# Row maxima of a head attention unit in one tile of 48 columns: one transpose, a 48-row copy and four placings

**Trace summary.** The page is one execution under the profiler, slowest core; times in us unless marked ns, Lnnn a source line. Parts: engine busy times, 40 slices in busy tenths (PEclk is TensorE's granted clock), DMA queues, the critical chain, the costliest instruction groups (busy, mean ns, idle before and its releaser), DMA issues. The chain is left out here.

```text
span 2573.2 us, 44204 instructions
## 1 busy us (share of the span) xinstructions
PE 2466.7 (96%) x17038; PEld 1221.6 (47%) x17038; DVE 1765.0 (69%) x2997; ACT 1732.6 (67%) x3068; POOL 318.3 (12%) x498
## 2 busy tenths in 40 slices
PE   5999999999999999999999999999999999999986
PEld 2444444444444444444444444555565555556565
DVE  5888888888988888888889613344344444444465
ACT  1788888888888888888888834556555555454543
POOL 0100100101101001001000000111111111111121
PEclk6999999999999999999999999999999999999988
DMA  6221211302202212112111110000000000000000
GB/s 171 80 69 42 89 39 33 105 22 50 89 23 49 89 48 79 50 33 93 36 25 24 31 28 26 13 13 13 13 13 21 13 21 13 21 1 9 1 9 25
DMA packets 54289, 104.35 MB, mean 41 GB/s; under 512 B 8208, under 2 KB 29872, under 8 KB 51888
## 3 DMA queue, kind: packets, MB, share of 16 engines
q1 hardware_dynamic: 54080, 101.52, 13.8%
HBM read 56.90 MB, written 43.55 MB: 39 GB/s over the span
## 5 line engine op out<-in xcount | busy, mean ns | idle before, releaser
L413 ACT ACTIVATE prob<-pair 128x512 f32<-128x512 f32 x2048 | 1111.3, 595 | 230.0 <-PE pair L485 192.5
L323 DVE TENSOR_REDUCE blk_max<-pair 128x2 f32<-128x1024 f32 x512 | 626.1, 1223 | 167.8 <-PE pair L475 151.4
L498 PE MATMUL pair<-prob,v_pad 128*32 128x256 f32 x8192 | 655.0, 391 | 6.7 <-ACT prob L413 0.6
L326 DVE TENSOR_REDUCE blk_max<-pair 128x16 f32<-128x1024 f32 x512 | 621.5, 1214 | 0.0
L475 PE MATMUL pair<-k_stack,q_stack 34*128 34x512 f32 x2048 | 518.4, 463 | 24.1 <-DMA q_stack<-z_scr 12.7
L485 PE MATMUL pair<-q_stack,k_stack 34*128 34x512 f32 x2048 | 530.0, 453 | 0.2
L485 PEld LDWEIGHTS pair<-q_stack,k_stack 34*128 34x128 f32 x2048 | 239.8, 184 | 262.0 <-ACT prob L413 214.2
L475 PEld LDWEIGHTS pair<-k_stack,q_stack 34*128 34x128 f32 x2048 | 208.2, 186 | 256.6 <-issue 174.3
L498 PEld LDWEIGHTS pair<-prob,v_pad 128*32 128x32 f32 x8192 | 161.3, 108 | 302.6 <-issue 161.5
L1366 ACT ACTIVATE hid<-pair,w_g 128x512 f32<-128x512 f32 x128 | 88.0, 688 | 275.3 <-PE pair L1536 274.1
L1536 PE MATMUL pair<-gated,w_h 128*128 128x512 f32 x512 | 230.2, 594 | 0.0
(11 more groups left out here) (189 smaller groups left out, 2377.8 us busy)
## 6 DMA issues: line engine op xcount, KB each, us to landing
q_stack<-q_scr SPq DMA_DIRECT2D x64, 256.0 KB
k_stack<-k_scr SPq DMA_DIRECT2D x64, 256.0 KB
q_scr<-X SPq DMA_DIRECT2D x7, 2048.0 KB, 6.8
k_scr<-X SPq DMA_DIRECT2D x14, 1024.0 KB, 10.6
X<-in_xT SPq DMA_DIRECT2D x8, 512.0 KB, 4.8
o_scr<-oT SPq DMA_DIRECT2D x256, 16.0 KB
inv<-r_scr SPq DMA_DIRECT2D x16, 256.0 KB, 3.3
o_in<-o_scr SPq DMA_DIRECT2D x16, 256.0 KB, 3.8
```

The lines of the kernel that those rows point to most:

```text
L323: dve.tensor_reduce(blk_max[:, u % 2, heads, q, 0], max_ps[half][:, :].rearrange("p (e k) -> p e k", e=2), AX_X, ALU.max).then_inc(max_tak ...
L326: dve.tensor_reduce(blk_max[:, u % 2, heads, q, 1:NBLK], max_ps[half][:, :].rearrange("p (e n k) -> p e n k", e=2, k=KBLK), AX_X, ALU.max) ...
L413: act.activation(prob[:, tile % 2, h, :], ring[bank_of(("s", tile * G + h))][:, :], ACT.Exp, scale=SCALE0).then_inc(exp_done, 1)
L498: mm = pe.matmul(acc[32 * h:32 * h + 32, cols], v_pad[g % 2][:, tile, h, :], prob[:, tile % 2, h, cols], start=(tile == 0 and half == 0), ...
```

**Starting point.**

| what | value |
|---|---|
| time, median of 3 runs | 2575.02 us (2574.21 to 2576.12) |
| profiled execution | 2574.96 us, span 2573.2 us |
| PE busy over the span | 2466.7 us (96%) |
| DVE busy | 1765.0 us (69%) |
| ACT busy | 1732.6 us (67%) |
| POOL busy | 318.3 us (12%) |
| transposes of the maxima, L507 | 256 |
| copies of the turned bank, L397 | 64 of 601 ns median |

**Reference program.**

```python
def body(carry, kv):
    out, m, l = carry
    K_blk, V_blk = kv
    scores = jnp.einsum('bhqd,bhkd->bhqk', Q, K_blk) * SCALE
    m_new = jnp.maximum(m, scores.max(axis=-1, keepdims=True))
    corr = jnp.exp(m - m_new)
    exp_scores = jnp.exp(scores - m_new)
    chunk_sum = exp_scores.sum(axis=-1, keepdims=True)
    l_new = chunk_sum * corr + chunk_sum
    out_new = out * corr + jnp.einsum('bhqk,bhkd->bhqd', exp_scores, V_blk)
    return ((out_new, m_new, l_new), None)
...
return out / l
```

**Patch.** The high and low parts of a unit's maxima (32 columns) and its differences (16 columns) are written side by side into one tile of 48 columns, where before there was a tile of 128 columns for each of the four query tiles. One transpose in place of four turns it, into 48 rows of 128; ScalarE copies these 48 rows of 128 elements in place of 128 rows of 512. Four DMAs of eight rows of 128 elements place the maxima, in place of two DMAs of four rows of 512; the difference is kept by one DMA of 16 rows in place of 4. The clearing of the old tile at the start, and a wait for it, are gone. The order of the work and the list of turns are the same.

```diff
@@ -83,8 +83,9 @@
         prob = sb("prob", [P, 2, G, CH])
         blk_max = sb("blk_max", [P, 2, G, QT, NBLK])
         first_max, row_max = sb("first_max", [P, 2, G, QT]), sb("row_max", [P, 2, G, QT])
-        max_parts = sb("max_parts", [P, QT, P])
-        maxT = [sb(f"maxT{i}", [P, CH]) for i in range(2)]
+        TOPS = 4 * G * QT // 2
+        max_parts = sb("max_parts", [P, TOPS + G * QT])
+        maxT = [sb(f"maxT{i}", [TOPS + G * QT, P]) for i in range(2)]
         zeros, minus = sb("zeros", [P, NT, G, HD]), sb("minus", [P, NT * G * HD])
         oT = den.oT
 
@@ -176,10 +177,12 @@
                     for kept in diff_kept:
                         sp.wait_ge(kept, b * (UNITS * 8) + UNITS * 8)
                 for e in range(2):
-                    sp.dma_start(q_st[g][64 * e + 32:64 * e + ROWS, :, part * CH:(part + 1) * CH].bitcast(F32),
-                                 maxT[u % 2][32 * e:32 * e + 4, :]).then_inc(max_placed, 16)
+                    for a in range(2):
+                        top = (2 * e + a) * TOPS // 4
+                        sp.dma_start(q_st[g][64 * e + 32:64 * e + ROWS, a, part * CH:(part + 1) * CH].bitcast(F32),
+                                     maxT[u % 2][top:top + TOPS // 4, :]).then_inc(max_placed, 16)
                 sp.dma_start(d_scr[b + u // UNITS, g * G:(g + 1) * G, part * CH:(part + 1) * CH],
-                             maxT[u % 2][64:64 + G, :]).then_inc(diff_kept[u % 2], 16)
+                             maxT[u % 2][TOPS:TOPS + G * QT, :]).then_inc(diff_kept[u % 2], 16)
 
             def keep_output(n, unit, v):
 
@@ -250,10 +253,9 @@
         def _(pool):
             pool.memset(zeros[:, :, :, :], 0.0).then_inc(const_set, 1)
             pool.memset(minus[:, :], -1.0).then_inc(const_set, 1)
-            pool.memset(max_parts[:, :, :], 0.0).then_inc(const_set, 1)
             pool.memset(v_pad[0][:, :, :, :], 0.0).then_inc(const_set, 1)
             pool.memset(v_pad[1][:, :, :, :], 0.0).then_inc(const_set, 1)
-            pool.wait_ge(const_set, 5)
+            pool.wait_ge(const_set, 4)
             for i in range(2):
                 pool.memset(v_pad[i][P - KBLK:P, NT - 1, :, HD:HD + 1], 1.0).then_inc(pads_set, 1)
             pool.wait_ge(pads_set, 2)
@@ -280,16 +282,16 @@
 
             def split_max(unit, u):
 
-                parts = max_parts[:, :, :].rearrange("p q (e r) -> p e q r", r=32)
-                tops = row_max[:, u % 2, :, :].rearrange("p (a e) q -> p e q a", e=2)
-                flat = zeros[:, 0, :, :].rearrange("p e (q a) -> p e q a", a=2)[:, 0:2, :, :]
+                parts = max_parts[:, 0:TOPS].rearrange("p (e a l q) -> p l e a q", e=2, a=2, l=2)
+                tops = row_max[:, u % 2, :, :].rearrange("p (a e) q -> p e a q", e=2)
+                flat = zeros[:, 0, 0:2, :].rearrange("p e (a q) -> p e a q", a=2)
                 wait(pool, max_turned, unit)
                 pool.wait_ge(max_done, unit + 1)
-                pool.tensor_tensor(parts[:, 0:2, :, 0:2].bitcast(F32R), tops, flat, ALU.add).then_inc(max_hi, 1)
-                pool.tensor_tensor(max_parts[:, :, 64:64 + G].rearrange("p q h -> p h q"), first_max[:, u % 2, :, :],
+                pool.tensor_tensor(parts[:, 0, :, :, :].bitcast(F32R), tops, flat, ALU.add).then_inc(max_hi, 1)
+                pool.tensor_tensor(max_parts[:, TOPS:TOPS + G * QT].rearrange("p (h q) -> p h q", h=G), first_max[:, u % 2, :, :],
                                    row_max[:, u % 2, :, :], ALU.subtract).then_inc(max_split, 1)
                 pool.wait_ge(max_hi, unit + 1)
-                pool.tensor_tensor(parts[:, 0:2, :, 2:4], tops, parts[:, 0:2, :, 0:2], ALU.subtract).then_inc(max_split, 1)
+                pool.tensor_tensor(parts[:, 1, :, :, :], tops, parts[:, 0, :, :, :], ALU.subtract).then_inc(max_split, 1)
 
             pad_values(0, 0, 0)
             split_max(0, 0)
@@ -394,7 +396,7 @@
 
                 act.wait_ge(max_turned, unit + 1)
                 wait(act, diff_kept[u % 2], (unit - u % 2) * 8)
-                act.activation(maxT[u % 2][:, :], ring[bank_of(("n", 0))][:, :], ACT.Copy).then_inc(max_copied, 1)
+                act.activation(maxT[u % 2][:, :], ring[bank_of(("n", 0))][0:TOPS + G * QT, 0:P], ACT.Copy).then_inc(max_copied, 1)
 
             for j in range(4):
                 copy_piece(0, j, max_ps[j // 2][:, j % 2 * CH:(j % 2 + 1) * CH])
@@ -502,10 +504,7 @@
 
             def turn_max(unit):
                 pe.wait_ge(max_split, unit * 2 + 2)
-                bank = ring[bank_of(("n", 0))]
-                for q in range(QT):
-                    mm = pe.transpose(bank[:, q * P:(q + 1) * P], max_parts[:, q, :], ident[:, :])
-                mm.then_inc(max_turned, 1)
+                pe.transpose(ring[bank_of(("n", 0))][0:TOPS + G * QT, 0:P], max_parts[:, :], ident[:, :]).then_inc(max_turned, 1)
 
             pe.wait_ge(w_loaded, 3 * 16)
             for j in range(4):
@@ -518,7 +517,6 @@
                 max_pair(0, 0, 0, s)
             for s in range(2):
                 max_pair(0, 1, 1, s)
-            pe.wait_ge(const_set, 5)
             turn_max(0)
             for s in range(2, LEAD):
                 max_pair(0, 1, 1, s)
@@ -526,7 +524,7 @@
             def batch(b, first, last):
                 for u in range(UNITS):
                     unit = b * UNITS + u
-                    pe.wait_ge(max_placed, (unit + 1) * 32)
+                    pe.wait_ge(max_placed, (unit + 1) * 64)
                     for tile in range(NT):
                         def ahead_max(h):
                             i = 2 * tile + h
```

**After the run.** About level: a run takes 0.44% less time than it did.

The changed kernel takes 2564.8 us (median of 5 runs, 2561.14 to 2565.64) against 2575.32 us before (2574.21 to 2576.39): a ratio of 0.9956, 95% interval 0.9945 to 0.9967, so 10.5 us faster.

What follows compares the result with a forecast made beforehand. TensorE was taken to set the pace within a unit, waiting for ScalarE at some seams. Saving 2.05 - 1.90 = 0.15 us per unit, times 64, gives about 10 us: 2565 us predicted, range 2548 to 2572.

Steps and rivals of the forecast that it cites:

- up to 0.5 us at each place: Seam behind tile 4: three of four transposes, 0.66 us in flight together, would give back at most this without another hold.
- the stretch behind tile 6: Seam without a transpose, 1.90 us, a score weight load waiting 0.31 us for the exponential; same wait expected behind tile 4.
- the case in which no wait forms: Seam behind tile 4: without the wait for the exponential, up to 32 us come back, about 2543 us; no separate chance.
- the shorter copy on ScalarE: Copy of the transposed maxima: it gets shorter, but ScalarE then waits for scores, so worth little.
- the 2.6 that was estimated: Placings of the maxima: four issues take about 2.6 us from 725.3 on, against 1.30 us for two.
- some 4.5: Us left for the placings to land, from last issue near 728 to next unit's matmuls at 732.77; nothing taken off.
- the sum: Seam behind tile 4: 2.05 - 1.90 = 0.15 us for a unit, times 64, about 10 us saved.

**Why the prediction was right.**

**Main cause.** The kernel got 10.5 us faster because three of four small transposes on TensorE were removed from each of 63 places (behind tile 4 in every head attention unit but the last), and only part of their time came back, since a wait for ScalarE lay right beneath them. The stretch from the last products of one tile to the first of the next went from 2.05 to 1.89 us there, and 63 x 0.16 = 10.1 us. With four transposes put back, and the short copy, narrow tile and four placings kept, the time was 2575.3 us, the same as before (ratio 1.0004). In the traces the three transposes make up 8.7 of the 10.95 us gained between the first and the last of these places; the other 2.25 come with the narrower tile, and the times do not show them.

**Only 0.16 us of what the transposes took comes back.** The prediction said that three of them might be worth up to 0.5 us at each place, but that the second score block of the next tile, whose bank must first be read by the last exponential of the tile before, would then wait; it read the size from the stretch behind tile 6, 1.90 us, where a turn in the ring of PSUM banks stays empty. That was right: the stretch with one transpose measured 1.89 us. With half of that one exponential left out it fell to 1.69 us and the kernel to 2553.7 us. The same omission in the kernel before gave nothing (2574.95 us, ratio 1.0001), as there the four transposes covered the wait. So without the wait the change would have given 0.36 us at each place, not the 0.5 that was read from 0.66 us in flight, and the gain of the case in which no wait forms was put too high: 2543 us were named for it, and 2553.7 measured. With three transposes the stretch was 1.91 us and the time 2568.1 us: of the 0.16 us about 0.04 came from the narrower tile (2.01 us with four narrow transposes), 0.10 from the first transpose removed, and only 0.02 from the other two together.

**The copy.** The prediction gave the shorter copy on ScalarE (261 ns for 601) little. With the whole bank copied again the kernel took 2564.84 us, so it is worth nothing that can be measured: behind the short copy ScalarE waited 0.29 us for scores, behind the long one it did not, and the next exponential started 1.62 us behind the products in both. ScalarE's busy time fell from 1732.6 to 1703.8 us without that setting the end.

**The placings.** Four issues took 2.62 us for 1.30, close to the 2.6 that was estimated, and left 4.86 us for landing (the forecast said some 4.5, but its own figures, 728 to 732.77, give 4.8); no wait for a placing is seen in the trace. They were not taken away alone, so that they cost nothing rests on the missing wait in the trace and on the run with four transposes, which bears them and is as fast as the kernel before.

**What the sum left out.** It counted 64 places at 0.15 us, 9.6 us, and nothing else. There are 63, at 0.16, for the maxima of the first unit are transposed ahead of the tiles. Another 0.02 to 0.03 us in each unit came in the tile behind (2.46 us in place of 2.49), for a reason that was not tried. In the profiled executions the first transpose behind a tile 4 also came 1.1 us earlier, at 74.27 us in place of 75.39. About 0.4 us of that is the one transpose in place of four at the start: from there to the first products of the first unit it took 7.34 us in place of 7.75, and 7.68 with four narrow transposes put back. The rest is not shown to come from the change, nor is a gain from the clearing of the old tile on GpSimd (525 ns) that is gone: the kernel with the one exponential halved, whose code up to there is that of the changed kernel, reached that transpose only at 75.64 us. About 0.9 us went the other way behind the head attention, no more than executions differ there: that stretch took 1114.5 us before, 1115.3 after, and 1115.1 to 1120.2 us in the five other kernels that were run, whose code there was the same. So it is in part luck that 10 us forecast and 10.5 measured lie so close; the 10.95 us between the first and the last of the places are the firmer number.

**Busy share said nothing.** TensorE was busy for 96% of the span before and after, waits included, since a matmul in flight covers the wait of the next: in one place, two matmuls from 718.39 to 718.89 us covered the wait that ended near 718.83. The Trainium skill (Perfetto Trace Analysis, Identifying the Most-Contended Engine) says that the busy share of matmuls is no good measure of how close a kernel is to the most that the hardware can do. The trace agrees: 0.2 us of wait at each place hid under it, and was seen only in the starts of the products and in two weight loads of 183 ns spread over 0.51 us.

**What to carry to other kernels.**

Before pricing work that is taken from the engine that sets the pace, look for a place in the same trace where that work is already missing: here the stretch behind tile 6, where a turn of the ring stays empty, took 1.90 us, and the changed stretch then took 1.89. Work that covers a wait pays only down to that wait, so the first piece removed may pay most and the next almost nothing (here 0.10 us for one transpose, 0.02 for two more). The check is to shorten the suspected wait in both kernels: it must pay in the one and not in the other.

**What the runs showed of the hardware.**

The width of the transposed tile counted less than the number of transposes. Four of 48 columns made a stretch of 2.01 us, four of 128 columns 2.05, and three of 48 columns 1.91. A weight load of a transpose took 102 ns with 48 columns and 140 ns with 128 columns. The Trainium skill (TensorE: Matmul & The Clock Gate, LDWEIGHTS (loading the stationary operand)) puts a load's time at about its columns divided by 1.2, in ns; an estimate by that is 40 and 107 ns. The order agrees with the trace, the proportion does not, and the measured 102 and 140 ns decide. Nor do the columns alone give the time: a score block's weight load, of 128 columns too, took 183 ns.

An issue of a small DMA on SyncE took 622 ns with 4 KB in it and 640 ns with 8 KB (medians), so splitting two placings into four doubled the time of issuing, though the bytes were the same. The issue that keeps the difference stayed one DMA of 8 KB and yet went from 414 to 622 ns (medians), with 16 rows in place of 4.
